# Transposing softmax rows by crossbar DMA instead of TensorE, in a transformer layer with causal attention and a dequantized feed-forward block

### Which function is being tuned?

```python
def _L0_attn_ref(x, Wqkv, bqkv, Wo, bo):          # x: (4, 2048, 2048), 16 heads of 128
    kqv = (x @ Wqkv + bqkv).reshape(b, s, 3, NUM_HEADS, HEAD_SIZE)
    q, k, v = kqv[:, :, 0], kqv[:, :, 1], kqv[:, :, 2]
    scores = jnp.einsum('bsnh,btnh->bnst', k, q) / math.sqrt(HEAD_SIZE)
    scores = jnp.triu(scores) + -10000.0 * jnp.tril(ones, k=-1)
    attn = jax.nn.softmax(scores, axis=2)
    out = jnp.einsum('bnkq,bknh->bqnh', attn, v).reshape(b, s, NUM_HEADS * HEAD_SIZE)
    return out @ Wo + bo

def _L0_ffn_ref(hidden_state, ...):               # weights are (uint8 - 128) * scale
    h = jax.nn.silu(hidden_state @ Wg.T) * (hidden_state @ Wu.T)
    return h @ Wd.T

x = x + _L0_attn_ref(_layernorm(x), Wqkv, bqkv, Wo, bo)
x = x + _L0_ffn_ref(_layernorm(x), ...)
```

### What does the change do?

The probability rows are no longer transposed by TensorE and copied by VectorE. For each item the sync engine issues one DMA that transposes the row through the crossbar, from `PB` to `PTT`; it waits until the row is scaled and, for the first item of a couple, until the buffer `PTT` is read. The exponential two items later waits for this DMA. The value product of a couple of items comes one step later, after the scores of the item two behind the last, and the fill is dealt out as 4, 4, 4, 4, 5, 6, 6, 7 quarters instead of 3, 3, 4, 4, 5, 6, 7, 8. In the last head pair the output projection starts one step later. The sync engine's other DMAs of this stage (the rows of x with the output bias, the output weights, the stores and loads of the rows beside the output projection) are issued by GpSimd instead, between its own work. The transposes of the normalized rows stay on TensorE.

```diff
-FILL = (3, 3, 4, 4, 5, 6, 7, 8)
+FILL = (4, 4, 4, 4, 5, 6, 6, 7)
+N_STEP = N_ITEM + 2
...
     def sync_prog(e):
...
-        for j in range(QT):
-            if j:
-                e.wait_ge(d_xs, 16 * j)
-            e.dma_start(out=XBT[:, :], in_=x_hbm[2 * j * 128:(2 * j + 1) * 128, :]
-                        ).then_inc(d_xl, 16)
...
+        for n in range(N_ITEM):
+            h, j = pl.items[n]
+            u = pl.unit(n)
+            before = pl.pt_before[u]
+            e.wait_ge(v_pn, n + 1)
+            if j % 2 == 0 and before is not None:
+                e.wait_ge(t_av, pl.n_av[before])
+            ext = 256 * (j + 1)
+            e.dma_start_transpose(
+                out=PTT[pl.pt_buf[u]][:, :].rearrange("p (b q) -> p b q", q=256)[
+                    :, 0:2 * (j + 1), (j % 2) * 128:(j % 2) * 128 + 128],
+                in_=PB[n % 2][:, 0:ext]).then_inc(d_pt[n % 2], 16)
...
     def vector_prog(e):
...
-            if n:
-                pt_evac(n - 1)
...
     def scalar_prog(e):
...
                 if n >= 2:
-                    e.wait_ge(t_tp, pl.n_tp[("p", n - 2, pl.groups(n - 2) - 1)])
+                    e.wait_ge(d_pt[n % 2], 16 * (n // 2))
                 e.activation(PB[n % 2][:, 0:ext], SC[:, pl.sc_off[n]:pl.sc_off[n] + ext], AF.Exp,
...
     def tensor_prog(e):
...
-            if n:
-                e.wait_ge(v_pn, n)
-                for g in range(pl.groups(n - 1)):
-                    nb = min(8, 2 * (pl.items[n - 1][1] + 1) - 8 * g)
-                    transpose8(("p", n - 1, g), PB[(n - 1) % 2], 8 * g, nb)
...
-            if n and pl.items[n - 1][1] % 2:
-                h, jp = u = pl.unit(n - 1)
+            if n >= 2 and pl.items[n - 2][1] % 2:
+                h, jp = u = pl.unit(n - 2)
...
                 wait_gen_free(e, ("av",) + u)
-                e.wait_ge(v_tp, pl.n_evac[("p", n - 1, pl.groups(n - 1) - 1)])
+                for m in (pl.at[(h, 2 * jp)], n - 2):
+                    e.wait_ge(d_pt[m % 2], 16 * (m // 2 + 1))
```

More of the change, by code:

```diff
@@ L160, in __init__ @@
         self.quarters = []
-        for n in range(N_ITEM + 1):
+        for n in range(N_STEP):
             if n < W7:
@@ L166, in __init__ @@
                 first = 0 if n == W7 else self.quarters[-1][1]
-                self.quarters.append((first, first + (8 if n - W7 >= 5 else 0)))
+                self.quarters.append((first, first + (8 if n - W7 >= 6 else 0)))
         self.n_pj = {}
@@ L196, in __init__, with tp @@
                 used[b] = n + 1
-        self.n_tp, self.tp_before, self.n_evac, order = {}, {}, {}, []
+        self.n_tp, self.tp_before, order = {}, {}, []
         self.gen_bank, self.gen_before, self._last, self._user, self._open = {}, {}, 1, {}, None
-        cnt = {"x": 0, "p": 0, "y": 0}
-        def tp(kind, k, groups):
-            for g in range(groups):
+        def tp(kind, k):
+            for g in range(2):
                 key = (kind, k, g)
@@ L208, in tp @@
                 self.n_tp[key] = len(order)
-                cnt["p" if kind == "p" else "x"] += 1
-                self.n_evac[key] = cnt["p" if kind == "p" else "x"]
         for u in START:
             if isinstance(u, int):
-                tp("x", u, 2)
+                tp("x", u)
             else:
@@ L217, in __init__ @@
                 self._end(("pj", 0, u))
-        for n in range(N_ITEM + 1):
-            if n:
-                tp("p", n - 1, self.groups(n - 1))
+        for n in range(N_STEP):
             a, b = self.quarters[n]
@@ L228, in __init__ @@
                     if key[0] == "wo" and key[1] % 4 == 1 and key[1] > 4:
-                        tp("y", key[1] // 4 - 1, 2)
-            if n and self.items[n - 1][1] % 2:
-                key = ("av",) + self.unit(n - 1)
+                        tp("y", key[1] // 4 - 1)
+            if n >= 2 and self.items[n - 2][1] % 2:
+                key = ("av",) + self.unit(n - 2)
                 self._begin(key, False)
@@ L237, in __init__ @@
             if w % 4 == 1:
-                tp("y", w // 4 - 1, 2)
-        tp("y", 7, 2)
+                tp("y", w // 4 - 1)
+        tp("y", 7)
     def _begin(self, key, stays=True):
@@ L252, in _end @@
             self._open = None
-    def groups(self, n):
-        return 1 if self.items[n][1] <= 3 else 2
     def unit(self, n):
@@ L366, in build_nc @@
     d_u8 = [S_(f"d_u8{i}") for i in range(2)]
+    d_pt = [S_(f"d_pt{i}") for i in range(2)]
     d_out = S_("d_out")
@@ L370, in build_nc @@
     v_eps, v_qb, v_bn, v_ag, v_ln = S_("v_eps"), S_("v_qb"), S_("v_bn"), S_("v_ag"), S_("v_ln")
-    v_msk, v_mx, v_ri, v_pn, v_tp = S_("v_msk"), S_("v_mx"), S_("v_ri"), S_("v_pn"), S_("v_tp")
+    v_msk, v_mx, v_ri, v_pn = S_("v_msk"), S_("v_mx"), S_("v_ri"), S_("v_pn")
     v_wo, v_dd, v_h, v_ys = S_("v_wo"), S_("v_dd"), S_("v_h"), S_("v_ys")
@@ L385, in wait_tp_free @@
         if k is not None:
-            e.wait_ge(v_tp if k[0] == "p" else s_tp, pl.n_evac[k])
+            e.wait_ge(s_tp, pl.n_tp[k])
     def wait_gen_free(e, key):
@@ L448, in sync_prog @@
+        e.wait_ge(t_qk, N_ITEM)
+        e.wait_ge(t_av, 64)
+        for ic in range(2):
+            e.dma_start(out=GUD8[ic][:, :],
+                        in_=row2d(ub_hbm[ic * U8_CHUNK:(ic + 1) * U8_CHUNK], 128)
+                        ).then_inc(d_u8[ic], 16)
+        e.dma_start(out=DSBC[:, :], in_=fpc("ds_row", 2048).partition_broadcast(128)
+                    ).then_inc(d_ds, 16)
         for ic in range(2, ICH):
@@ L490, in gpsimd_prog @@
             for j in (p - 1,) if p < 7 else (p - 1, p):
-                if j == 0:
+                if j:
+                    e.wait_ge(d_xs, 16 * j)
+                else:
                     e.wait_ge(d_bo, 16)
+                e.dma_start(out=XBT[:, :], in_=x_hbm[2 * j * 128:(2 * j + 1) * 128, :]
+                            ).then_inc(d_xl, 16)
                 e.wait_ge(d_xl, 16 * (j + 1))
@@ L498, in gpsimd_prog @@
                 i.then_inc(p_bo, 1)
+                e.wait_ge(p_bo, j + 1)
+                e.dma_start(out=xb_hbm[j * 128:(j + 1) * 128, :], in_=XBT[:, :]
+                            ).then_inc(d_xs, 16)
+        e.wait_ge(d_wobf, 16 * 8)
+        e.wait_ge(d_xs, 16 * QT)
+        e.wait_ge(t_pj, last_pj(7, "v"))
+        e.dma_start(out=WO[0][:, :], in_=wo_bf[0:128, :]).then_inc(d_wo[0], 16)
+        e.wait_ge(t_pj, last_pj(7, "q"))
+        e.dma_start(out=YSL[0][:, :], in_=xb_hbm[0:128, :]).then_inc(d_ysl[0], 16)
+        for d in (1, 2, 3):
+            e.dma_start(out=WO[d][:, :], in_=wo_bf[d * 128:(d + 1) * 128, :]
+                        ).then_inc(d_wo[d], 16)
+        for j in (1, 2):
+            e.dma_start(out=YSL[j][:, :], in_=xb_hbm[j * 128:(j + 1) * 128, :]
+                        ).then_inc(d_ysl[j], 16)
         for j in range(QT):
             e.wait_ge(v_ln, LN_X + j + 1)
+            if j < 6:
+                e.dma_start(out=x2_hbm[j * 128:(j + 1) * 128, :], in_=YSL[j % 3][:, :]
+                            ).then_inc(d_sp[j % 3], 16)
             if j >= 2:
@@ L508, in gpsimd_prog @@
             i.then_inc(p_nm, 1)
+            if j + 3 < QT:
+                e.wait_ge(p_nm, LN_X + j + 1)
+                e.wait_ge(d_sp[j % 3], 16 * (j // 3 + 1))
+                e.dma_start(out=YSL[j % 3][:, :], in_=xb_hbm[(j + 3) * 128:(j + 4) * 128, :]
+                            ).then_inc(d_ysl[j % 3], 16)
         e.wait_ge(t_wo, 32)
@@ L751, in pj_quarter @@
                             "q": lambda: 8 * u[2] + 7}[u[0]]()
-                    e.wait_ge(s_tp, pl.n_evac[("x", need, 1)])
+                    e.wait_ge(s_tp, pl.n_tp[("x", need, 1)])
             if u[0] == "v":
@@ L768, in pj_quarter, with transpose8 @@
                 i.then_inc(t_pj, 1)
-        def transpose8(key, src, c0, nb):
+        def transpose8(key, src, c0):
             ps = TP[(pl.n_tp[key] - 1) % 2]
             wait_tp_free(e, key)
-            for b in range(nb):
+            for b in range(8):
                 i = e.transpose(ps[:, b * 128:(b + 1) * 128],
@@ L782, in tensor_prog @@
                 for g in range(2):
-                    transpose8(("x", u, g), XTM[u % 2], 8 * g, 8)
+                    transpose8(("x", u, g), XTM[u % 2], 8 * g)
             else:
@@ L790, in ty @@
             for g in range(2):
-                transpose8(("y", j, g), YTM[j % 2], 8 * g, 8)
+                transpose8(("y", j, g), YTM[j % 2], 8 * g)
         def wo_quarter(w, q):
@@ L870, in tensor_prog @@
                     e.wait_ge(s_ex, N_ITEM)
-                    e.wait_ge(s_tp, pl.n_evac[("y", 3, 1)])
+                    e.wait_ge(s_tp, pl.n_tp[("y", 3, 1)])
                     gate_up(GP, GD, 0, (0,))
@@ L875, in tensor_prog @@
                     ty(7)
-                    e.wait_ge(s_tp, pl.n_evac[("y", 7, 1)])
+                    e.wait_ge(s_tp, pl.n_tp[("y", 7, 1)])
                     gate_up(GP, GD, 0, (1,)).then_inc(t_gate, 1)
```

### What did one profiled run look like?

How to read it: one execution, slowest core, us unless ns; L and a number is a source line. 1 busy time by engine, 2 the same in 40 slices (tenths; PEclk the granted TensorE clock), 3 DMA queues, 4 the chain that set the end, 5 groups by cost and what they waited for, 6 DMA issues and landing times.

```text
span 2315.5 us, 32249 instructions; the slowest of 8 cores (2310.7 to 2315.5 us)
## 1 busy us (share of the span) xinstructions
PE 2232.5 (96%) x12736; PEld 1180.2 (51%) x12736; DVE 916.1 (40%) x1290; ACT 670.5 (29%) x758; POOL 118.7 (5%) x122
## 2 busy tenths in 40 slices
PE   3999999999999989999999999999999999999999
PEld 2647667576675744444444444444444444444444
DVE  3435555555555556422322322323323323323223
ACT  2533333333333333333032032132131231230320
POOL 2310010100102011200000000000000000000000
PEclk9999999999999989999999999999999999999999
DMA  8361431423415152241011011010010110110103
GB/s 222 132 143 37 92 77 37 94 40 85 92 28 118 61 198 107 83 164 55 14 55 41 14 55 41 28 55 28 28 60 23 41 55 14 43 67 1 55 28 146
DMA packets 23282, 159.61 MB, mean 69 GB/s; under 512 B 2784, under 2 KB 2912, under 8 KB 11488
## 3 DMA queue, kind: packets, MB, share of 16 engines
q1 hardware_dynamic: 18144, 117.45, 14.5%
q0 software_dynamic: 4704, 39.85, 9.5%
q10 hardware_dynamic: 288, 0.25, 0.0%
HBM read 168.03 MB, written 31.46 MB: 86 GB/s over the span
## 4 chain that ended last, share of the span: by engine, by line
PE 93%; DVE 2%; issue 1%; ACT 1%; DMA 1%; POOL 0%; DVEq 0%; ACTq 0%; POOLq 0%; SPq 0%
PE SC L860 38%; PE DN L899 19%; PE GEN L765 14%; PE GEN L756 9%; PE GEN L803 4%; PE TP L774 3%; PE GEN L848 3%; PE SC L822 3%; DMA CST<-f_blob 1%; DMA XT<-x_full 0%; DVE BST L525 0%; DVE STAT L582 0%; POOL XTM L474 0%; ACT PB L701 0%; DVE PB L590 0%
## 5 line engine op out<-in xcount | busy, mean ns | idle before, releaser
L860 PE MATMUL SC<-YF,GD 128*128 128x512 bf16 x2048 | 454.2, 380 | 1.7 <-ACT YF L671 1.7
L860 PE MATMUL SC<-YF,UD 128*128 128x512 bf16 x2048 | 452.6, 379 | 0.0
L899 PE MATMUL DN<-DDG,HBUF 128*128 128x512 bf16 x2048 | 444.6, 379 | 1.4 <-issue 0.6
L612 DVE SCALAR_TENSOR_TENSOR HBUF<-SC,CST,SIG 128x1024 bf16<-128x1024 f32 x64 | 82.2, 1284 | 669.3 <-PE SC L860 669.3
L860 PEld LDWEIGHTS SC<-YF,GD 128*128 128x128 bf16 x2048 | 200.6, 98 | 244.5 <-issue 4.0
L899 PEld LDWEIGHTS DN<-DDG,HBUF 128*128 128x128 bf16 x2048 | 200.2, 98 | 244.5 <-issue 5.1
L860 PEld LDWEIGHTS SC<-YF,UD 128*128 128x128 bf16 x2048 | 200.4, 98 | 241.7
L737 ACT ACTIVATE SIG<-SC,CST 128x1024 f32<-128x1024 f32 x64 | 71.3, 1113 | 714.1 <-PE SC L860 714.1
L701 ACT ACTIVATE PB<-SC,STAT 128x512 bf16<-128x512 f32 (+7 forms) x128 | 156.2, 1220 | 299.2 <-DVE STAT L582 299.1
L756 PE MATMUL GEN<-WV,XH 128*128 128x256 bf16 x2048 | 237.3, 276 | 1.8 <-ACT XH L661 1.8
L756 PEld LDWEIGHTS GEN<-WV,XH 128*128 128x128 bf16 x2048 | 200.2, 99 | 26.1 <-issue 1.9
(11 more groups left out here) (52 smaller groups left out, 1200.1 us busy)
## 6 DMA issues: line engine op xcount, KB each, us to landing
GUD<-u_blob SPq DMA_DIRECT2D x64, 768.0 KB, 4.3
XT<-x_full SPq DMA_DIRECT2D x16, 1024.0 KB, 6.8
WV<-f_blob POOLq DMA_DIRECT2D x8, 1024.0 KB, 8.4
WQ<-f_blob POOLq DMA_DIRECT2D x8, 1024.0 KB, 12.2
XBT<-x_full SPq DMA_DIRECT2D x8, 1024.0 KB, 4.9
wo_bf<-f_blob POOLq DMA_DIRECT2D x8, 1024.0 KB, 18.7
xb<-XBT SPq DMA_DIRECT2D x8, 1024.0 KB, 14.2
WO<-wo_bf SPq DMA_DIRECT2D x4, 2048.0 KB, 17.1
```

The lines of the kernel that those rows point to most:

```text
L860: i = e.matmul(ps[:, tg * 512:(tg + 1) * 512], W[ic % 2][:, c * 128:(c + 1) * 128], YF[tg][:, c * 512:(c + 1) * 512], start=(c == 0), stop ...
L899: i = e.matmul(DN[:, d * 512:(d + 1) * 512], HBUF[:, cc * 1024 + j * 128:cc * 1024 + (j + 1) * 128], DDG[cc // 4][:, (cc % 4) * 2048 + d * ...
```

### How fast was the old version?

| | before |
|---|---|
| median of 3 runs | 2317.52 us (2317.2 to 2498.5) |
| profiled execution: time, span | 2317.09 us, 2315.5 us |
| TensorE matmul busy | 2232.5 us (96%) |
| VectorE busy | 916.1 us (40%) |
| ScalarE busy | 670.5 us (29%) |
| GpSimd busy | 118.7 us (5%) |
| granted TensorE clock, slowest core | 0.993 of full speed |
| DMA, whole span | 159.61 MB, 69 GB/s |
| DMA share, 130 to 480 us | 0.35, 75 GB/s |

### Faster or slower?

Run time went up by 4.9%.

The changed kernel takes 2430.6 us (2427.2 to 2434.9 in four runs), where the kernel before takes 2317 us: slower, by a ratio of 1.049 (95% interval 1.046 to 1.052).

What follows compares the result with a forecast made beforehand. TensorE was taken to bound the attention stage; 2317.5 us less 63 us of transposes and 9 us of waits gave 2245 us, plus 15 us for later drain and longer waits: 2260 us, range 2236 to 2420 us.

Steps and rivals of the forecast that it cites:

- 63 us of transposes leave TensorE's stream: TensorE in attention: removing 1,152 probability transposes, at 55 ns for one more, takes 63 us out of its stream.
- One step more gives the transfer 7 to 10 us: Latest item, scaled to transposes: delaying the value product one step, 4 us or longer, allows the crossbar transfer 7 to 10 us.
- An item of 512 KB takes 3.4 to 7.1 us: Crossbar transfer of a 512 KB item: 3.4 to 7.1 us, from rows moving 1 MB in 6.8 and 14.2 us.
- both bounds fit: Latest item's transfer: 3.4 and 7.1 us both fit its 7 to 10 us, the slower barely beside weight loads.
- The slower of its two rows: Nearest profile row used for the crossbar rate: 1 MB in 14.2 us, 74 GB/s.
- The strongest other way: Crossbar at 37 GB/s: 64 us of transfers a head, 14 us longer each, about 2540 us; slower by over 2%: 0.30.
- The sum of 2260 us: Whole kernel: 2317.5 less 63 and 9 gives a floor of 2245 us, plus 15 us: 2260 us.
- the 15 us put for the later drain and longer waits: Added to the 2245 us floor: last head's pipeline drains one step later and some waits lengthen, 15 us.
- the rivals: Experiments' theories of crossbar delay: three GpSimd transfers issued together; crossbar too slow by itself; one load beside it is enough.

### Why was the prediction wrong?

The main cause: the crossbar transfer of the widest item is issued at the very moment at which the last projection of a pair lets GpSimd issue its loads, and it is then through only when they are. Alone it lands within 5.1 to 6.1 us; in the changed kernel, beside three or four transfers of 1 MB each, it took 22.7 to 34.8 us. The value product waited 148 us for crossbar transfers in all, 144 us of it for the widest items in seven waits, more than twice the 63 us that the removed transposes were to save. With the later weight loads left out, so that none ran beside these transfers, the kernel took 2285.8 us against 2317 us before; with them, 2430.6 us.

How much goes with the loads can be read per pair of heads (span of one pair, TensorE's busy time in it, and the difference, its idle time):

| beside the widest item | one pair | busy | idle | widest transfer |
|---|---|---|---|---|
| kernel before, no crossbar transfers | 95.7 us | 94.3 us | 1.4 us | none |
| nothing (all later weight loads left out) | 88.3 us | 86.0 us | 2.3 us | 5.1 to 5.3 us |
| query load | 96.6 us | 87.5 us | 9.1 us | 10 to 15 us |
| query load and rows of x | 102.2 us | 87.9 us | 14.3 us | 13 to 20 us |
| the change: these and the cast copy | 112.1 us | 87.7 us | 24.4 us | 23 to 35 us |

Each row is one pair; over six pairs the last three rows have means of 96.1, 99.8 and 110.1 us. For the first row, the stretch of one pair in the kernel before, and the first item's scores where it begins (the columns are those of the stretches above):

```profile
229.80:325.50 95.70, 94.29 (x712) 62.42 (x713) 53.10 (x88) 36.16 (x60) 7.11 (x10) 1.00 0.33 67
```

Point by point:

- "63 us of transposes leave TensorE's stream" was right. Its busy time in an undisturbed pair fell from 94.3 to 86.0 us, 8.3 us, which over eight pairs is 66 us.
- "One step more gives the transfer 7 to 10 us" was right: a transfer of 15.0 us left TensorE waiting 6.8 us, so about 8 us are covered.
- "An item of 512 KB takes 3.4 to 7.1 us" was right for a transfer alone (5.1 to 6.1 us). The step that failed is the next: that both bounds fit "with little to spare beside the weight loads". It did not ask what is in flight at the moment at which the widest item needs its transfer. The slower of its two rows even showed the hold-up: 14.2 us for 1 MB, the store of the rows of x on the sync engine's queue, was read as a rate and halved for half the bytes. Before the change six of these eight stores, issued 6 to 7 us after GpSimd's query load, landed in 13.9 to 14.6 us and one beside a second copy in 24.1 us; the last, at 749.0 us with no load beside it, landed in 5.4 us. What was read as a price per byte was for the larger part a wait for GpSimd's loads, which a smaller transfer does not shorten. The term that was put at 3.4 to 7.1 us measured 22.7 to 34.8 us at the end of six pairs and 29.0 us at the end of a seventh; even the very first item, an eighth as wide, took 18.3 us beside such loads. The change also put the load of x on GpSimd's queue.
- The strongest other way, a crossbar at 37 GB/s and 14 us more in every head, named the wrong cause: the crossbar was fast enough, and TensorE waited for its transfers in nine of 64 value products, about once per pair.
- The sum of 2260 us was the time with next to no wait. Without loads beside the transfers a pair gains 7.4 us and six such pairs 43.7 us. The first pair, still beside loads, takes 4.6 us longer, and from the last pair on it is 6.7 us: together, with 0.3 us before them, a span of 2282.8 instead of 2315.5 us. How much of the 15 us put for the later drain and longer waits is needed was not measured alone.

The timeline before the change could have told what is in flight. There the widest item is scaled from 513.65 to 514.40 us, and two us later the last query projection has ended and releases these (start, us, engine, line, operation, idle before):

```profile
516.37 0.53 POOL L464 DMA_DIRECT2D WQ<-f_blob  x1 [17.59 <-PE GEN L765]
516.88 0.51 POOL L486 DMA_DIRECT2D wo_bf<-f_blob  x1
```

The 113 us of the change come together thus: six pairs, from 234.1 to 894.5 us, take 110.1 us each on average instead of 95.9 us, 85 us more; the first pair takes 5 us more; 24 us come after that, in the last pair and behind it, where the transfer of the widest item just before that pair met three loads of output weights and three of x, took 29.0 us and made TensorE wait 27.8 us; 1 us is gained before the first pair.

What tells the rivals apart: the same three transfers issued one at a time cost 102 to 107 us a pair and 2397.4 us, so bringing them apart returns less than half, because each alone still holds up whichever crossbar transfer it meets. That the crossbar is not too slow by itself shows in the changed kernel too: an item of 512 KB issued at 526.0 us, with no GpSimd packet in the trace until it was through, landed in 4.3 us, while the one issued at 458.0 us took 29.9 us. The copy described in runs of 2 KB instead of rows of 32 KB changed nothing (2427.3 us).

How the loads hold the transfer up, the packets of the two queues tell. From 461 to 471 us of the changed kernel GpSimd's queue got through 161 packets and 1.89 MB, and the sync engine's queue through 147 crossbar packets of 256 bytes: about one for one, though those of GpSimd's queue had 11.7 KB on average. With the copy in short runs it was 1157 and 1158 from 446 to 462 us, again one for one. The widest transfer has 2,048 packets. Beside 336 packets of the three loads, or 1,328 with the copy in short runs, it cannot be through before GpSimd's queue is empty, so its time goes by the bytes that are queued there. That packets go in turn is read from these stretches; no run was made to test it.

The Trainium skill has, in "DMA: Bandwidth & Descriptors", section "Rules for kernel authors", that issuing transfers from different engines gives no bandwidth of its own, since all run on the same 16 DMA engines and interleave. This trace agrees: the DMA share was 1.09 from 461 to 488 us, while the transfer from the sync engine and the three from GpSimd ran together.

The clock adds a little. Around a wait of 21.6 us, from 461 to 488 us, TensorE worked 5.4 of 27 us, and its mean granted clock was 0.70 of 2.4 GHz, between its two levels of 1.2 and 2.4 GHz; it was 0.66 in the 6 us after the wait and 1.00 in the next 6. The busy time of a pair shows the price, 87.7 us instead of 86.0 us, though the trace of the former has 8 matmul records fewer.

### What carries over to other kernels?

Work moved from an engine to DMA becomes a transfer with a deadline, and its time is not its size over a rate but what is queued on the shared DMA engines when it is issued. Before such a move, list for each deadline the transfers that the same event releases: here the end of a pair's projections released 3 MB of loads in the same 1.3 us as the widest transposition. Count packets too: a crossbar transfer of 2,048 packets got through one for each longer packet of the other queue, so it was done when that queue was. Loads that were harmless while nothing waited for a DMA (a median of 12.2 us for the query weights in the kernel before) then set the pace.

### What did the runs show of the hardware that was not expected?

- Crossbar transfers alone are quick: 2.3 us to landing for the smallest item of 64 KB, 5.3 us for the widest of 512 KB; 448 KB more in 3.0 us is an estimate of 150 GB/s, and while its packets moved alone (322 to 328 us) the trace has 195 to 229 GB/s in the slices that they fill. The Trainium skill ("Advanced Engine Details and Errata", section "X-Bar Transpose (TRN2)") expects 350 to 400 GB/s; both are well below, and still were enough.
- Two queues at work together got through packets about one for one, 161 and 147 in 10 us, but 1.89 MB and 0.04 MB: the transfer in packets of 256 bytes gets few bytes through beside the one in long packets.
- The sync engine is held as well: with the query load beside it, issuing the widest transfer took 10.9 us (1.7 to 1.9 us in the two undisturbed pairs), so that the next items' transfers are issued late too.
- In the changed kernel the cores fall into two groups: 2419 to 2429 us for cores 0, 2, 4 and 6, and 2386 to 2395 us for the others (2311 to 2316 us for all before). The waits for transposed rows are 148.1 us on core 0 and 109.3 us on core 1. With the copy in short runs the groups overlap (2408 to 2426 and 2382 to 2425 us), and without the loads they are gone (2268 to 2283 us). Why the even cores' transfers take longer was not tried.
